# A cross-attention, self-attention and FP4 feed-forward layer on one core: branching early on the mask, projecting queries once per pair of heads, and rounding the FP4 weights during the cross-attention

**Trace summary.** One profiled execution on the slowest core, in us unless ns is written; L12 is line 12 of the kernel. 1 busy time (PEld: TensorE's weight loads), 2 busy tenths in 40 slices (PEclk: granted clock), 3 DMA queues, 4 the chain that ended last, 5 costly groups with the idle time before them and its releaser, 6 DMA issues. The chain is left out here.

```text
span 2624.6 us, 69635 instructions
## 1 busy us (share of the span) xinstructions
PE 2537.4 (97%) x26068; PEld 1815.9 (69%) x26068; DVE 2064.9 (79%) x7772; ACT 2111.5 (80%) x3201; POOL 130.0 (5%) x276
## 2 busy tenths in 40 slices
PE   6999999999999999999999999999999999988887
PEld 3777777777777777777777676777777776765564
DVE  5877777888778777777888777877777788758777
ACT  4888888888888888888888888888888888855772
POOL 0000000000000000000000000000000000020000
PEclk9999999999999999999999999999999999987998
DMA  2000000010000000020000000110000000110000
GB/s 94 8 10 9 9 9 4 7 55 25 9 9 9 9 9 9 9 73 8 3 9 7 9 9 8 41 40 9 9 9 9 4 7 7 38 39 1 2 7 10
DMA packets 43860, 42.25 MB, mean 16 GB/s; under 512 B 24032, under 2 KB 38528, under 8 KB 43648
## 3 DMA queue, kind: packets, MB, share of 16 engines
q1 hardware_dynamic: 43648, 40.18, 4.9%
HBM read 39.12 MB, written 1.05 MB: 15 GB/s over the span
## 5 line engine op out<-in xcount | busy, mean ns | idle before, releaser
L472 DVE MAX8 cand<-scores 128x8 f32<-128x128 f32 x4096 | 825.1, 276 | 268.8 <-issue 266.2
L516 DVE SCALAR_TENSOR_TENSOR probs<-scores,top,probs 128x1024 f32<-128x1024 f32 x512 | 647.3, 1292 | 149.2 <-POOLq L350 147.0
L621 ACT ACTIVATE probs<-scores,neg_max 128x1024 f32<-128x1024 f32 x512 | 590.0, 1163 | 1.8 <-DVE neg_max L492 1.8
L760 PE MATMUL ring<-keys,q_x 64*128 64x512 f32 x2048 | 510.0, 617 | 5.6 <-issue 5.6
L593 ACT ACTIVATE scores<-ring 128x1024 f32<-128x1024 f32 x512 | 503.9, 1025 | 13.5 <-PE ring L760 5.3
L783 PE MATMUL o_acc<-pt,values 128*64 128x128 f32 x8192 | 504.8, 276 | 0.0
L593 ACT ACTIVATE pt<-ring 128x1024 f32<-128x1024 f32 x512 | 499.0, 1039 | 3.5 <-PE ring L775 3.5
L729 PE MATMUL ring<-wv_x,ctx_sb 128*128 128x128 f32 x4096 | 492.8, 279 | 0.1
L729 PEld LDWEIGHTS ring<-wv_x,ctx_sb 128*128 128x128 f32 x4096 | 468.5, 192 | 27.6 <-issue 26.5
L721 PE MATMUL ring<-ctx_sb,wk_x 128*128 128x512 f32 x1024 | 467.8, 600 | 0.0
L783 PEld LDWEIGHTS o_acc<-pt,values 128*64 128x64 f32 x8192 | 443.3, 137 | 17.3
(11 more groups left out here) (193 smaller groups left out, 1528.1 us busy)
## 6 DMA issues: line engine op xcount, KB each, us to landing
ctx_sb<-ctx_t SPq DMA_DIRECT2D x16, 1024.0 KB, 5.2
wq_x<-w_pack SPq DMA_DIRECT2D x32, 128.0 KB, 2.3
wk_x<-w_pack SPq DMA_DIRECT2D x32, 128.0 KB, 2.2
wv_x<-w_pack SPq DMA_DIRECT2D x32, 128.0 KB, 2.1
wo_x<-w_out SPq DMA_DIRECT2D x32, 128.0 KB, 2.0
x_sb<-x SPq DMA_DIRECT2D x1, 1024.0 KB, 5.6
out<-x_out SPq DMA_DIRECT2D x8, 128.0 KB, 1.7
gate_in<-w_gate SPq DMA_DIRECT2D x1, 768.0 KB, 4.4
```

Source lines behind the costliest of these rows:

```text
L472: last = dve.max(cand[:, h, head, 8 * k:8 * k + 8], scores[:, h, head, k * GRP:(k + 1) * GRP])
L516: dve.scalar_tensor_tensor(out=probs[:, head, chunk], in0=scores[:, par, head, chunk], scalar=top[:, par, head, TOPK - 1:TOPK], in1=probs[ ...
L621: act.activation(probs[:, head, chunk], scores[:, par, head, chunk], ACT.Exp, bias=neg_max[:, par, head:head + 1], scale=float(D) ** -0.5, ...
L760: ins = pe.matmul(dst, q_sb[rows, h, :], keys[rows, c * CH:(c + 1) * CH], start=True, stop=not with_mask)
```

**Old kernel.**

| what | before |
| --- | --- |
| time, median of 3 runs | 2627.98 us |
| profiled execution: its time, its span | 2626.43 us, 2624.6 us |
| PE / DVE / ACT / POOL busy | 97% / 79% / 80% / 5% of the span |
| 1070 to 2200 us (cross-attention, 1130 us): PE, DVE, ACT busy | 1130.00, 900.36, 954.71 us |
| masking of probabilities on DVE (L516), 512 instructions | 647.3 us busy, idle just before 149.2 us, of it 147.0 us released by POOL |
| last copy of the keys made before the branch ends | 27.47 us |
| 2348 to 2358 us (first steps of the second block): DVE busy, PE busy, PE clock | 9.24 us, 8.65 us, 0.50 |
| one 128x512 product of the weight rounding on DVE (L1092) | 692 ns |
| first keys of the context, DMA of 1024 KB, from issue to landing | 5.2 us, issued at 5.22 us |

**Computes.**

```python
# x (4, 256, 256), ctx (4, 4096, 256), mask (4, 4096), all float32
# 1. cross-attention: 16 heads of 64, the 32 largest scores of each row kept
q, k, v = ln(x) @ Wq * inv_temp, ctx @ Wk, ctx @ Wv      # per head
s = q @ k.T / 8;  s = where(mask, s, -inf);  p = softmax(s)
p = p * (s >= the 32nd largest of the row);  p = p / (sum(p) + 1e-8)
x = x + (p @ v) @ Wo
# 2. self-attention: 16 heads of 16 over 256 positions, on ln(x) + an encoding
x = x + layernorm(z + attention(z) @ Wo.T + bo) * gamma + beta,  z = ln(x) + encoding
# 3. feed-forward, each operand rounded to FP4 in blocks of 16
scale = max(max(abs(block)) / 6, 1e-12);  fp4(w) = nearest(GRID, w / scale) * scale
h = silu(fp4(ln(x)) @ fp4(w_gate).T) * (fp4(ln(x)) @ fp4(w_up).T)    # 704 wide
x = x + fp4(h) @ fp4(w_down).T
```

**Patch.** Three things change.

- Opening: the count of missing mask elements is summed across partitions by a matmul and converted on VectorE, where GpSimd did both. TensorE branches on it before anything else, and the opening uses of the ring lie inside each branch, the first key projection ahead of the transposes of the rows. The X use of the very first window is gone.
- Queries: one projection of 256 rows per pair, in the second window's X, in place of one of 128 rows in each window. ScalarE scales both halves there, the second one into a new tile, and copies that in the first window of the next pair.
- FP4 weights: they are rounded in 30 pairs of the cross-attention, 160 columns a pair (4480 in all, the last pieces done again), the first five VectorE instructions in the first window and the other five in the second, both ahead of the fourth group of scores. SyncE loads each piece and stores it rounded in DRAM. The second block loads the rounded weights with one DMA and its nine rounding steps are gone.

```diff
-    return w <= UNIT_COUNT + 2
+    return 1 <= w <= UNIT_COUNT + 2
...
-PROLOGUE = [("N", 0, c) for c in range(2)] + [("Q", 0, 0), ("K", 1, 0), ("K", 1, 1)]
+PROLOGUE = [("K", 1, 0), ("N", 0, 0), ("N", 0, 1), ("Q", 0, 0), ("K", 1, 1)]
...
+BLK = 16
+I = 704
+IT = -(-I // P)
+PIECE = 10 * BLK
+WEIGHT_COLUMNS = 2 * IT * DM + TT * I
+PIECES = WEIGHT_COLUMNS // PIECE
+ROUNDS = PAIRS - 2
+assert PIECES * PIECE == WEIGHT_COLUMNS and PIECES <= ROUNDS
+ROUND_HALF = 1.5 * 2.0 ** 22
...
+    w_rounded = nc.dram_tensor("w_rounded", (P, WEIGHT_COLUMNS), F32, kind="Internal").ap()
...
+    q_next = sb("q_next", [P, P])
...
+    pieces = xq_first[:].rearrange("p t c -> p (t c)")
+    piece_in, piece, piece_step = (pieces[:, i * PIECE:(i + 1) * PIECE] for i in range(3))
+    piece_scale, piece_inv = sb("piece_scale", [P, PIECE // BLK]), sb("piece_inv", [P, PIECE // BLK])
...
+        def load_piece(k):
+            first = min(k, PIECES - 1) * PIECE
+            end = first + PIECE
+            cut = next((at for _, at in w_ffn if first < at < end), first + PIECE // 2)
+            for at, stop in ((first, cut), (cut, end)):
+                w, begin = next((w, start) for w, start in w_ffn[::-1] if start <= at)
+                sp.dma_start(piece_in[:, at - first:stop - first], w[:, at - begin:stop - begin]).then_inc(piece_there, 16)
+        sp.sem_inc(piece_out, 16)
+        load_piece(0)
         for g in range(PAIRS + 1):
+            if 2 <= g <= ROUNDS + 1:
+                sp.wait_ge(piece_made, g - 1)
+                first = min(g - 2, PIECES - 1) * PIECE
+                sp.dma_start(w_rounded[:, first:first + PIECE], piece).then_inc(piece_out, 16)
+                if g - 1 < ROUNDS:
+                    load_piece(g - 1)
...
-                sp.wait_ge(ring_free, at(g, ("X", 0, 0)) + 1)
...
-        pool.wait_ge(missing_counted, 1)
-        pool.partition_all_reduce(missing_all[:], missing[:], RUNS, RMAX).then_inc(missing_step, 1)
-        pool.wait_ge(missing_step, 1)
-        pool.tensor_copy(missing_int[:, 0:1], missing_all[:]).then_inc(missing_ready, 1)
...
+        dve.wait_ge(missing_summed, 1)
+        dve.tensor_copy(missing_int[:, 0:1], o_acc[0][0:1, 0:1]).then_inc(missing_ready, 1)
...
         def rows_first():
+            dve.wait_ge(piece_out, 16 * (ROUNDS + 1))
...
+        def piece_there_now(g):
+            return not isinstance(g, int) or 1 <= g <= ROUNDS
+        def blocked(t):
+            return t.rearrange("p (k e) -> p k e", e=BLK)
+        def over_blocks(t):
+            return t.unsqueeze(2).broadcast_to((P, PIECE // BLK, BLK))
+        def scale_piece(g):
+            dve.wait_ge(piece_there, 32 * g)
+            dve.tensor_reduce(piece_scale[:], blocked(piece_in), AX.X, ALU.max, apply_absolute_value=True)\
+                .then_inc(piece_link, 1)
+            dve.wait_ge(piece_link, 1)
+            dve.tensor_scalar(piece_scale[:], piece_scale[:], 1.0 / 6.0, 1e-12, ALU.mult, ALU.max).then_inc(piece_link, 1)
+            dve.wait_ge(piece_link, 2)
+            dve.reciprocal(piece_inv[:], piece_scale[:]).then_inc(piece_link, 1)
+            dve.wait_ge(piece_link, 3)
+            dve.tensor_scalar(piece_inv[:], piece_inv[:], 1.0 - 2.0 ** -24, None, ALU.mult).then_inc(piece_link, 1)
+            dve.wait_ge(piece_link, 4)
+            dve.wait_ge(piece_out, 16 * g)
+            dve.tensor_tensor(blocked(piece), blocked(piece_in), over_blocks(piece_inv[:]), ALU.mult)\
+                .then_inc(piece_link, 1)
+        def round_piece():
+            dve.wait_ge(piece_link, 5)
+            dve.tensor_scalar(piece_step.bitcast(U32), piece.bitcast(U32), 0x7F800000, None, ALU.bitwise_and)\
+                .then_inc(piece_link, 1)
+            dve.wait_ge(piece_link, 6)
+            dve.tensor_scalar(piece_step, piece_step, 1.0, ROUND_HALF, ALU.max, ALU.mult).then_inc(piece_link, 1)
+            dve.wait_ge(piece_link, 7)
+            dve.tensor_tensor(piece, piece, piece_step, ALU.add).then_inc(piece_link, 1)
+            dve.wait_ge(piece_link, 8)
+            dve.tensor_tensor(piece, piece, piece_step, ALU.subtract).then_inc(piece_link, 1)
+            dve.wait_ge(piece_link, 9)
+            dve.sem_clear(piece_link)
+            dve.tensor_tensor(blocked(piece), blocked(piece), over_blocks(piece_scale[:]), ALU.mult)\
+                .then_inc(piece_made, 1)
...
+                if c == 3 and piece_there_now(g):
+                    if h == 0:
+                        scale_piece(g)
+                    else:
+                        round_piece()
...
-        def take_q(half, src):
-            for head in range(2):
-                rows = slice(head * D, (head + 1) * D)
-                ins = act.activation(q_sb[rows, half, :], src[rows, :], ACT.Copy, scale=temps[rows, head:head + 1])
+        def take_q(src, second):
+            for half, dst in enumerate((q_sb[:, 0, :], second)):
+                for head in range(2):
+                    rows = slice(head * D, (head + 1) * D)
+                    ins = act.activation(dst[rows, :], src[rows, half * P:(half + 1) * P], ACT.Copy,
+                                         scale=temps[rows, head:head + 1])
             return ins
...
-            if not isinstance(g, int) or g + h < PAIRS:
-                ins = take_q(1 - h, src[:, 256:256 + P])
+            if h and (not isinstance(g, int) or g + 1 < PAIRS):
+                ins = take_q(src[:, 256:256 + T], q_next[:])
+            if not h and (not isinstance(g, int) or 1 <= g < PAIRS):
+                ins = copy(q_sb[:, 1, :], q_next[:])
...
-        def project_q(g, half, dst):
-            row = (g // NB) * T + half * P
+        def project_q(g, dst):
+            row = (g // NB) * T
             for c in range(2):
                 last = pe.matmul(dst, wq_sb[:, c, :],
-                                 xnT[:, c, row:row + P] if isinstance(g, int) else xnT[:, c, bass.ds(row, P)],
+                                 xnT[:, c, row:row + T] if isinstance(g, int) else xnT[:, c, bass.ds(row, T)],
                                  start=(c == 0), stop=(c == 1))
...
-        pe.wait_ge(ident_step, 3)
-        pe.wait_ge(xn_ready, 1)
-        for use in PROLOGUE:
-            kind, _, n = use
-            slot = slot_of(-1, use)
-            begin(-1, use)
-            if kind == "N":
-                turn_x(n, slot).then_inc(ring_full, 1)
-            elif kind == "Q":
-                pe.wait_ge(weights_in, 48)
-                pe.wait_ge(ring_free, 2)
-                project_q(0, 0, ring[slot][:, 0:P]).then_inc(ring_full, 1)
-            else:
-                need_context(0, n)
-                project_k(n, slot).then_inc(ring_full, 1)
-        pe.wait_ge(ring_free, len(PROLOGUE))
-        pe.wait_ge(pick_ready, 1)
-        pe.wait_ge(ones_ready, 1)
-        pe.wait_ge(bias_ready, 1)
+        def prologue():
+            for use in PROLOGUE:
+                kind, _, n = use
+                slot = slot_of(-1, use)
+                begin(-1, use)
+                if kind == "N":
+                    if n == 0:
+                        pe.wait_ge(ident_step, 3)
+                        pe.wait_ge(xn_ready, 1)
+                    turn_x(n, slot).then_inc(ring_full, 1)
+                elif kind == "Q":
+                    pe.wait_ge(ring_free, at(-1, ("N", 0, 1)) + 1)
+                    project_q(0, ring[slot][:, 0:T]).then_inc(ring_full, 1)
+                else:
+                    if n == 0:
+                        pe.wait_ge(weights_in, 48)
+                    need_context(0, n)
+                    project_k(n, slot).then_inc(ring_full, 1)
+            pe.wait_ge(ring_free, at(-1, ("Q", 0, 0)) + 1)
+            pe.wait_ge(pick_ready, 1)
+            pe.wait_ge(bias_ready, 1)
...
-            if not isinstance(g, int) or g + h < PAIRS:
-                if h:
-                    pe.wait_ge(weights_in, 48 * (g + 2))
-                ins = project_q(g + h, 1 - h, ring[slot][:, 256:256 + P])
+            if h and (not isinstance(g, int) or g + 1 < PAIRS):
+                pe.wait_ge(weights_in, 48 * (g + 2))
+                ins = project_q(g + 1, ring[slot][:, 256:256 + T])
...
         def all_pairs(with_mask):
+            prologue()
             for g in range(2):
...
+        pe.wait_ge(ones_ready, 1)
+        pe.wait_ge(missing_counted, 1)
+        pe.matmul(o_acc[0][0:1, 0:1], ones[0:RUNS, :], missing[:], start=True, stop=True).then_inc(missing_summed, 1)
         pe.wait_ge(missing_ready, 1)
-        flag = pe.value_load(missing_int[0:1, 0:1], min_val=0, max_val=RUN)
+        flag = pe.value_load(missing_int[0:1, 0:1], min_val=0, max_val=B * S)
...
-    gate_in = sb("gate_in", [P, IT * DM])
-    up_in = sb("up_in", [P, IT * DM])
-    down_in = sb("down_in", [P, TT * I])
+    weights = sb("weights", [P, WEIGHT_COLUMNS])
+    gate_in, up_in, down_in = (weights[:, at:at + n] for at, n in
+                               ((0, IT * DM), (IT * DM, IT * DM), (2 * IT * DM, TT * I)))
...
```

(60 more changed lines are left out.)

**Predicted.** TensorE was taken to bound the cross-attention, a chain of waits the opening, and VectorE the second block's first steps. 2628 - 8 (opening) - 11 (queries) - 14 (weights) = 2595 us, 2580 to 2611 us in 8 of 10 cases.

**Effect.** The kernel now needs 0.77% less time.

| what | before | after |
| --- | --- | --- |
| time, median | 2626.09 us (2622.74 to 2628.06, 4 runs) | 2605.14 us (2601.24 to 2606.51, 4 runs) |
| ratio, 95% interval | 1 | 0.9923 [0.9909, 0.9936] |
| profiled execution: time, span | 2626.43 us, 2624.6 us | 2604.29 us, 2602.5 us |
| PE / DVE / ACT busy | 97% / 79% / 80% | 97% / 81% / 81% |
| first scores; first X use with a count (PE starts) | 32.05; 60.76 us | 28.13; 53.54 us |

The kernel is 21 us faster. The two traces differ by 22.1 us, and the starts of the same instructions say where. "Lead" is how much earlier the changed kernel is at that point.

What follows compares the result with a forecast made beforehand.

Steps and rivals of the forecast that it cites:

- The queries: Cross-attention: one 256-row query projection in place of two of 128 saves 0.37 us in each of 31 pairs, 11 us.
- four matmuls of about 0.21 us with some 0.05 around them, 0.9 us: Query projection of 256 rows on TensorE: claimed to take 0.9 us, against 1.28 us for a pair of 128-row ones.
- The weights: Second block: nine roundings of 5.3 us leave VectorE, shortening its first steps; 14 us.
- 1.6 us on average: Second block: average gain per step without rounding, less where VectorE has other work or TensorE runs at half clock.
- 4.71 us as forecast: Second block: a step without rounding takes 4.71 us, the loop of logits, maximum and exponentials, against 6.62 us.
- the shortfall that the forecast named as the most likely: Second block: a smaller gain, with steps staying at about 6 us by TensorE's low clock.
- The opening: Start of the kernel: scores 6 to 7 us earlier and some 2 us more from the clock, 8 us.
- The branch now falls into the wait for the rows, and so does one key projection: Opening, TensorE: branch and one key projection (3.5 us) fit in the wait for rows; scores 6 to 7 us earlier.
- the 2 us forecast: Opening: some 2 us more because the first scores ran at a low clock, 3.79 us against 1.99 us later.
- The rounding on VectorE costs nothing in the cross-attention, as forecast: Cross-attention: about 1.3 us of new VectorE work a window, just ahead of a 2.3 us flag wait, costs nothing.
- The rival of a slower kernel by late masks: Cross-attention: VectorE work delays masked probabilities, TensorE waits; 30 pairs of 2.6 us, 78 us, giving 2673 us; slower 0.03.

Runs made afterwards that it cites:

- two projections in one use: Against the changed kernel: the 256 query rows projected in the same one use, but as two groups of 128 rows, eight matmuls for four; 2604.46 us in a single run.

**Why the prediction was right in its direction and 10 us too low.**

The forecast was 2595 us, from 8 us in the opening, 11 us from the queries and 14 us from the weights, 33 us in all; 2605.14 us was measured, a gain of 21 us against a median of 2626.09 us before. The main cause of the gain of 21 us is what was named: three pieces of time on the path that sets the end are gone. By the starts of the same instructions in the two traces they are 7.2 us in the opening (1.6 us of it given back at once), 6.4 us of query projections in the pairs, and 11.2 us in the first nine steps of the second block (4.0 us given back later); smaller gains of 1.6 and 1.3 us at the end of the cross-attention and the start of the second block make the rest of 22.1 us. Most of the miss is in two terms.

- The queries (one projection of 256 rows a pair in place of two of 128), forecast at 0.37 us a pair, were mis-sized. The step that failed is "four matmuls of about 0.21 us with some 0.05 around them, 0.9 us": the projection of 256 rows took 1.06 us. A projection of 128 rows took 0.64 us, of which 4 times 0.107 us are columns, and the other 0.21 us stay whatever the width. The columns are the same either way, so a pair saves one 0.21 us and no more: 71.268 us before, 71.041 us after. With the projections put back alone a pair took 71.266 us, and with one visit of TensorE to the projection in each pair but twice the matmuls 71.066 us. In 31 pairs that is 7 us in place of 11 us. The number could be read in the trace of before: 0.64 less four times the column time should have been taken over to the wide projection.
- The weights (their rounding moved out of the second block's first nine steps), forecast at 14 us, gave 11.2 us there. The step that failed is "1.6 us on average"; it was 1.2 us. Where VectorE no longer sets the pace, some steps take 4.71 us as forecast, but two keep TensorE busy throughout (9.06 and 6.75 us), and at half clock a step with the same loop of logits, maximum and exponentials takes 6.32 us. The average came to 6.1 us, which is the shortfall that the forecast named as the most likely. And the forecast took the gain as kept to the end. In the traces of before and after, the steps from the tenth maximum on took 214.0 and then 218.0 us. With only the weights' part made, eleven runs gained 5.8 us (ratio 0.9976 [0.9967, 0.9985]) while the nine steps were 11.2 us shorter in its trace. With the rounding put back alone the nine steps were 11.4 us longer, but the rest took 207.6 us against 218.0 us, and the kernel took 2609.4 us (ratio 0.9944 [0.9927, 0.9961]).
- What gives and takes there is, as far as the traces show, TensorE's clock. The same step took 6.65 us at a granted clock of 0.68 and 5.21 us at 1.00. With twelve transposes of no use put into a lull of 1.67 us ahead of it, it took 5.22 us at 1.00, and the whole kernel 2599.7 us in place of 2605.1 us (intervals that just overlap; 3.3 us in the traces). So filling the lull kept the clock up in that trace; but with the rounding put back the same lull of 1.67 us, unfilled, was followed by a step of 5.21 us at 1.00. The lull makes the low clock likely (six of seven unfilled traces) and does not by itself bring it. Why more lulls were followed by it after the change than before stays open: the profiled execution of the kernel with only the weights' part lost nothing there, and the executions that lost 5 us more were not traced. The Trainium skill, page "TensorE: Matmul & The Clock Gate", section "What's actually happening", says that the engine's default is throttled and recent activity releases it; the filled lull agrees with that.
- The opening (the branch taken first, one key projection ahead of the rows), forecast at 8 us, gave 7.2 us by the first X use (the point of a window at which TensorE counts rows and projects queries; here in window 1), but not by the way that was told; that the sum came so near is in part luck. "The branch now falls into the wait for the rows, and so does one key projection" failed: the branch came out at 15.32 us, after the rows were ready (14.4 us), because it took 7.5 us and not the 4.6 us of before. Ahead of the one instruction packet in that gap lie 4.9 us with busy DMA engines, against 2.2 us with idle ones before. The scores began 3.9 us earlier and not 6 to 7. The clock made up for it: from the first scores to the third, 8.4 us (32.05 to 40.45) became 5.5 us (28.13 to 33.67), against the 2 us forecast, and 0.55 us came from the query projection of the first window. Then 1.6 us went to a low clock right behind. With the opening put back alone, the kernel was 7.0 us later at the first X use, 4.1 us later at the second, and took 2609.3 us.
- The rounding on VectorE costs nothing in the cross-attention, as forecast. A pair takes 71.041 us with it and 71.041 us without it. It fills a wait of VectorE for GpSimd's flag, which is 151.8 us in all without it and 73.0 us with it. The rival of a slower kernel by late masks had no part in it.

The timed effects of undoing one part are 2.6 us (queries), 4.3 us (weights) and 4.1 us (opening), together 11 us of 21 us. Each is uncertain by some 4 us, and none of the three intervals is clear of the changed kernel's, 0.9909 to 0.9936; the sizes above rest on the traces. They needn't add up: the clock gives a different share back in each, and with the queries put back TensorE neither paused behind the loop over the pairs nor ran at half clock there, which took the 6.0 us by which it was behind down to 2.6 us. How the 10 us between them and the whole divide into noise, clock and pauses stays open.

**What to carry to other kernels.**

When two short matmul groups are joined to one, subtract the column time from the measured group first: only what is left is saved, once per group that goes away. A gain in a stage where TensorE has lulls can be worth less than was taken off the limiting engine, as what takes over may run at the lower clock; read the granted clock of the later stretches beside their length before the gain is taken as kept. Work for an engine was free here where it stood just ahead of a wait that is longer than it, and the distance between two uses of the busiest engine, to a hundredth of a microsecond, shows it where the whole time can't.

**What the runs showed of the hardware.**

- Nearly the same instructions of the second block (1374 and 1390 on TensorE) took 207.6 and 218.0 us from the tenth maximum to the end, at mean granted clocks of 0.94 and 0.88. Four kernels that share that block's code (the changed kernel, queries put back, opening put back, two projections in one use) agree within 1.1 us there (217.9 to 219.0 us), though they reach it at different times, while a fifth with the same code (weights alone) took 214.2 us.
- A lull of 1.67 us on TensorE was followed by a step at a granted clock of 0.68 in the changed kernel, and by the same step at 1.00 with the weights put back. With transposes whose output nothing reads the idle time there fell to 0.36 us, the step ran at 1.00, and the kernel's span became 3.3 us shorter in the trace, and its median time 5.4 us.
- The value load and branch ahead of the pairs' code cost TensorE 7.5 us at the start, beside a full load of DMA, and 4.6 us 20 us later, beside none. One 16 KB packet on an instruction queue lies in each gap; it took 1.0 us both times, and started 4.9 and 2.2 us into the gap.
- Behind the loop over pairs, TensorE stood still for 0 to 3.5 us with no wait that the profile shows: 3.22 us before, 2.48 us after, 2.76 us with the weights put back, 1.64 us with the opening put back, 3.5 us with the weights alone, and none with the queries put back or with two projections in one use. One 16 KB packet on an instruction queue ends within each of the five pauses, and TensorE goes on 1.2 to 1.5 us behind its end. With the clock behind it, the two windows there take 71.1 us without a pause and up to 77.5 us with one (from an X use to the one two windows later), which moves the end by as much between traces.
